# Cross attentions of a two-layer decoder: the second eight heads of each tile shifted and summed by VectorE, exponentiated by one ScalarE instruction

## Chip, cores and metric

The kernel runs on all 8 NeuronCores of one Trainium2 chip. Four sequences of 1024 tokens are split in halves, so each core owns 512 tokens; no core waits for another. The metric is the device time in microseconds of the slowest core, the median of several executions.

## What is computed

Two decoder layers of width 256. Each applies a mixer, a cross attention to a context of 77 tokens, and a feed-forward part, with a layer norm after each. The change touches the two cross attentions alone:

```python
# layer 0: 16 heads of 16, learned relative position bias
scores  = jnp.einsum('bhtd,bhsd->bhts', q, k) + bias          # 77 keys
weights = jax.nn.softmax(scores, axis=-1)
attn    = jnp.einsum('bhts,bhsd->bhtd', weights, v) ;  out = attn @ wo
# layer 1: 16 heads of 64, one null key in front: 78 keys
sim  = jnp.einsum('bhid,bhjd->bhij', l2norm(q)*q_scale, l2norm(k)*k_scale) * 8.0
attn = jax.nn.softmax(sim, axis=-1)
out  = layer_norm((attn @ v) @ Wout, g_out)
```

All of it is float32.

## The kernel before

A core's 512 tokens are four tiles (NB = 4) of 128 rows, one token to a partition. Everything after the first mixer is one block in which each engine runs a hand-written list in order; engines meet in semaphores. A helper (`Steps`) makes VectorE and ScalarE wait for the end of almost every instruction of their own before the next.

Both cross attentions use one class, `Attend`: `a0` for layer 0 (77 keys, with bias, `valued` = values already multiplied by the output matrix) and `a1` for layer 1 (78 keys, no bias, queries normalised by the factor `rq` of each row and head). A tile's scores are 16 heads x 80 columns. They are handled in two halves of eight heads (HS = 8, two PSUM banks each): half 0 in banks 0 and 1, half 1 in banks 2 and 3. Their steps:

- `scores` (L1503, TensorE): four matmuls for a half. They overwrite the scores of the tile before, so they wait for whoever read those last.
- `maxima` (VectorE): for the first two tiles of `a0` ("near", where the bias varies by position) it adds the bias into the SBUF buffer `sc` (L1551), takes the maximum of each head (L1552) and negates it (L1553). For the other two tiles of `a0` (the bias is one number a head, `far`), and for all of `a1`, it takes the maximum straight from PSUM (L1555) and works out the negative of it (L1557 and L1558, or L1560).
- `exp` (ScalarE): eight ACTIVATE instructions, one a head, each with the maximum as bias and the sum as accumulator (L1531); each is followed by an ACTIVATION_READ_ACCUMULATOR. A small copy (L1534) then signals `exped`.
- `normalise` (VectorE): reciprocal of the eight sums (L1565) and the product of all weights of the half with them (L1567), signal `weights`.
- `turn_weights` (L1512, TensorE): ten 128 x 128 transposes of a tile in three parts; the first part needs half 0 alone. `copy_weights` (L1539, ScalarE): three copies to `pT`. `weigh` (L1521, TensorE): ten products with `valued` into bank 7. `take` (L1572 or L1574, L1575, VectorE): adds the result to the residual (or copies it) and starts the layer norm's statistics.

The order of a tile b is written out: TensorE does the transposes of b, scores of b+2 half 0, six products of b, scores of b+2 half 1, the last four products. ScalarE does the exponentials of b+1 half 0, the copies of b, the exponentials of b+1 half 1. VectorE does:

```python
                    for b in range(NB):
                        if b == NB - 1:
                            between[0]()
                        self.normalise(dve, do, b, 0)
                        if b + 1 < NB:
                            self.maxima(dve, do, b + 1, 0)
                        if b == 0:
                            between[2]()
                        self.normalise(dve, do, b, 1)
                        if b + 1 < NB:
                            self.maxima(dve, do, b + 1, 1)
                        if b:
                            self.take(dve, do, b - 1)
```

`between[0]` is, in `a0`, the layer norm of tiles 0 and 1 (L237 to L252), and in `a1` the output norm of these tiles (`cross1_out`, up to L246). `between[2]` is, in `a0`, a copy of the layer 1 values from PSUM (L1684). After `a0` VectorE quantises the input of the feed-forward part (`ffn_in_dve`, L1741 and on), while GpSimd adds a bias to the same rows (L2346). The profile counts each float32 product or score matmul as two instructions (x8 for a half's scores, x12 for six products).

Of the kernel before, what the change touches and what calls it, by code (L numbers as in the profile page):

```python
# [18 lines left out]
ALU = mybir.AluOpType  # L19
ACT = mybir.ActivationFunctionType  # L20
X = mybir.AxisListType.X
# [69 lines left out]
def bc(ap, n):  # L91

    return ap.unsqueeze(len(ap.shape)).broadcast_to(list(ap.shape) + [n])
# [23 lines left out]
def decoder(nc, A, out):  # L117
    ctx = ExitStack()
    with ctx:
        def sb(name, shape, dt=F32, c=ctx):  # L120
            return c.enter_context(nc.sbuf_tensor(name, shape, dt))
# [1338 lines left out]
        def later_stages():  # L1460
# [17 lines left out]
            HS = XH // 2  # L1478

            parts = [(range(n, min(n + 4, KC)), -(-min((n + 4) * P, XH * KP) // (HS * KP))) for n in range(0, KC, 4)]  # L1480
            sc = sb("sc", [P, 2, XH, KP])
            mxs, nm, sums = (sb(n, [P, 2, XH]) for n in ("score_max", "minus_max", "exp_sums"))
# [3 lines left out]
            class Attend:  # L1486
# [8 lines left out]
                def near(self, b):  # L1495
                    return self.biased and b < NEAR

                def scores(self, pe, b, half):
                    if b:

                        pe.wait_ge(self.free if self.near(b - 1) else self.exped, 2 * b - 1 + half)
                    for bank, first, lhs, rhs in self.scores_of(b, half):
                        m = pe.matmul(PS[:, bank, first * KP:(first + 2) * KP], lhs, rhs, start=True, stop=True)  # L1503
                    m.then_inc(self.scored, 1)
# [20 lines left out]
                def exp(self, act, do, b, half):  # L1525

                    act.wait_ge(self.less_max, 2 * b + half + 1)
                    last = HS * half + HS - 1
                    for s in range(HS * half, last + 1):
                        src = sc[:, b % 2, s, 0:self.keys] if self.near(b) else PS[:, s // HB, s % HB * KP:s % HB * KP + self.keys]  # L1530
                        do(act.activation(sc[:, b % 2, s, 0:self.keys], src, ACT.Exp, bias=nm[:, b % 2, s:s + 1],  # L1531
                                          scale=1.0 if self.rq is None else self.rq[:, b, s:s + 1], accum_out=sums[:, b % 2, s:s + 1]), lag=HS - 1 if s < last else 0)

                    do(act.activation(spare[:, :], sums[:, b % 2, last:last + 1], ACT.Copy), self.exped)  # L1534
# [6 lines left out]
                def maxima(self, dve, do, b, half):  # L1541

                    h = slice(HS * half, HS * half + HS)
                    dst, mx, neg = sc[:, b % 2, h, 0:self.keys], mxs[:, b % 2, h], nm[:, b % 2, h]
                    src = PS[:, 2 * half:2 * half + 2, 0:HB * KP].rearrange("p n (h m) -> p n h m", m=KP)[:, :, :, 0:self.keys]
                    dve.wait_ge(self.scored, 2 * b + half + 1)
                    if b >= 2:

                        dve.wait_ge(self.turned, len(parts) * (b - 1))
                    if self.near(b):  # L1550
                        do(dve.tensor_tensor(dst.rearrange("p (n h) m -> p n h m", n=2), src, bias[:, b, h, :].rearrange("p (n h) m -> p n h m", n=2), ALU.add), self.free)  # L1551
                        do(dve.tensor_reduce(mx, dst, X, ALU.max))  # L1552
                        do(dve.tensor_scalar(neg, mx, -1.0, None, ALU.mult), self.less_max)  # L1553
                        return
                    do(dve.tensor_reduce(mx.rearrange("p (n h) -> p n h", n=2), src, X, ALU.max))  # L1555
                    if self.biased:
                        do(dve.tensor_tensor(mx, mx, far[:, h], ALU.add))  # L1557
                        do(dve.tensor_tensor(neg, far[:, h], mx, ALU.subtract), self.less_max)  # L1558
                    else:
                        do(dve.scalar_tensor_tensor(neg, mx, -1.0, self.rq[:, b, h], ALU.mult, ALU.mult), self.less_max)  # L1560

                def normalise(self, dve, do, b, half):
                    h = slice(HS * half, HS * half + HS)
                    dve.wait_ge(self.exped, 2 * b + half + 1)
                    do(dve.reciprocal(sums[:, b % 2, h], sums[:, b % 2, h]))  # L1565
                    v = sc[:, b % 2, h, 0:self.keys]
                    do(dve.tensor_tensor(v, v, bc(sums[:, b % 2, h], self.keys), ALU.mult), self.weights)  # L1567

                def take(self, dve, do, b):
# [844 lines left out]
        far = sb("far", [P, XH])  # L2414
# [47 lines left out]
        route(delta_sems[1:])  # L2462
        delta_sems[0].close()
        later_stages()


# [72 lines left out]
```

## Time and profile before

| | |
|---|---|
| median of 3 runs | 503.39 us (502.78 to 504.79) |
| the profiled execution, its own time | 506.81 us |
| its span on the slowest core (core 1) | 505.0 us |
| spans of the other cores | 498.3 to 503.0 us |
| busy: TensorE, VectorE, ScalarE, GpSimd | 81%, 64%, 46%, 13% |
| cross attention of layer 0, about | 228 to 286 us of the span |
| cross attention of layer 1, about | 404 to 460 us of the span |

The profile is of one execution, 3.4 us above the median; 1.8 us of its time lie outside the span. A busy share is a mean over stages with different limits, so the two attentions are read by themselves. In the chain that ended last TensorE holds 32% of the span, VectorE 12%, ScalarE 7%.

### The profile page before, as it was taken

The numbers are of one execution on the slowest core, as the hardware profiler recorded it, in microseconds if no ns is written. First come the engines' busy times: TensorE is split into PE (matmuls) and PEld (weight loads), VectorE is DVE, ScalarE is ACT, GpSimd is POOL, SyncE is SP. The second block draws the span as 40 slices with busy tenths as digits, with TensorE's granted clock in tenths as the row PEclk, the third lists the DMA queues.
The fourth block names the chain that finished last, engine by engine and source line by source line (L and its number), as shares of the span: only waits on it lengthen the run. The fifth ranks groups of instructions, "written<-read, shape, count | busy, mean of one in ns | idle before, by whom it ended". The sixth has DMA issues, their size and how long they took to land.

```text
span 505.0 us, 7185 instructions; the slowest of 8 cores (498.3 to 505.0 us)
## 1 busy us (share of the span) xinstructions
PE 410.9 (81%) x2393; PEld 326.9 (65%) x2393; DVE 322.8 (64%) x831; ACT 232.8 (46%) x639; POOL 64.0 (13%) x75
## 2 busy tenths in 40 slices
PE   2994489989988389967989889889999889895850
PEld 1463388889988235856568537668888778774520
DVE  0566668798997754484567898729430535577557
ACT  1556768765665114224278475222222454981200
POOL 6000149322205600000101100000000000001000
PEclk9977889999999579697879999999999987999595
DMA  7700000000005035635000040500000000000001
GB/s 202 236 19 3 0 1 1 3 0 1 2 2 167 0 70 116 174 77 172 2 1 3 0 166 2 167 0 2 0 2 0 0 1 0 3 0 1 1 0 42
DMA packets 22949, 20.70 MB, mean 41 GB/s; under 512 B 10635, under 2 KB 21400, under 8 KB 22400
## 3 DMA queue, kind: packets, MB, share of 16 engines
q1 hardware_dynamic: 22784, 20.23, 14.2%
q8 instruction: 19, 0.31, 0.2%
q0 software_dynamic: 128, 0.02, 0.2%
q14 instruction: 18, 0.15, 0.1%
HBM read 19.68 MB, written 0.56 MB: 40 GB/s over the span
## 4 chain that ended last, share of the span: by engine, by line
PE 32%; DVE 12%; ACT 7%; issue 3%; ACTq 0%; DVEq 0%
PE PS L1993 6%; PE PS L2000 5%; PE PS L1521 4%; ACT sc L1531 3%; PE PS L1503 3%; PE PS L2081 2%; PE PS L1957 2%; PE PS L2458 2%; PE PS L2073 1%; PE PS L294 1%; DVE sc L1567 1%; PE PS L1512 1%; PE PS L1634 1%; PE PS L1796 1%; PE PS L1971 1%
## 5 line engine op out<-in xcount | busy, mean ns | idle before, releaser
L1012 DVE SCALAR_TENSOR_TENSOR branch<-ywq,midw,branch 128x512 f32<-128x512 f32 x48 | 36.0, 816 | 0.1
L1993 PE MATMUL PS<-bias,bk 128*128 128x256 f32 x128 | 32.8, 381 | 1.5 <-ACT bias L300 1.5
L2000 PE MATMUL PS<-bv,xvw 128*128 128x256 f32 x128 | 32.5, 379 | 0.0
L2034 ACT ACTIVATE xvw<-PS 128x256 f32<-128x256 f32 x32 | 12.3, 384 | 40.8 <-PE PS L1993 40.7
L955 POOL COPY kT<-KU 128x512 f32<-128x512 f32 x24 | 18.5, 775 | 95.5 <-ACT KU L842 49.6
L1531 ACT ACTIVATE sc<-PS,minus_max,rq 128x78 f32<-128x78 f32 x64 | 25.7, 430 | 5.7 <-DVE minus_max L1560 5.5
L1993 PEld LDWEIGHTS PS<-bias,bk 128*128 128x128 f32 x128 | 24.0, 190 | 5.1 <-ACT bias L300 2.0
L2000 PEld LDWEIGHTS PS<-bv,xvw 128*128 128x128 f32 x128 | 24.3, 190 | 3.4
L2350 POOL TENSOR_TENSOR resid<-xa,bet 128x512 f32<-128x512 f32 x2 | 2.5, 1261 | 175.2 <-DVE xa L252 175.2
L1521 PE MATMUL PS<-xvw,pT 128*128 128x256 f32 x80 | 20.9, 418 | 0.2 <-ACT pT L1539 0.2
L1521 PEld LDWEIGHTS PS<-xvw,pT 128*128 128x128 f32 x80 | 16.2, 209 | 3.6 <-issue 1.2
L1521 PE MATMUL PS<-O,pT 128*128 128x256 f32 x80 | 18.3, 380 | 0.2 <-ACT pT L1539 0.2
L475 DVE SCALAR_TENSOR_TENSOR acckv<-rawkv,convw,acckv 128x512 f32<-128x512 f32 x24 | 16.1, 747 | 3.6 <-ACT acckv L442 3.5
L1503 PE MATMUL PS<-O,hidden 128*128 128x160 f32 x64 | 14.0, 386 | 3.3 <-ACT spare L1534 2.5
L2081 PE MATMUL PS<-xT,ywq 128*128 128x256 f32 x64 | 15.3, 387 | 1.5 <-ACT xT L300 1.5
L1521 PEld LDWEIGHTS PS<-O,pT 128*128 128x128 f32 x80 | 14.8, 190 | 2.2 <-issue 0.4
L1531 ACT ACTIVATE sc<-sc,minus_max 128x77 f32<-128x77 f32 x32 | 11.0, 347 | 11.0 <-DVE minus_max L1553 10.9
L300 ACT ACTIVATE xT<-PS 128x512 f32<-128x512 f32 x8 | 4.8, 597 | 23.6 <-PE PS L294 23.6
L1503 PEld LDWEIGHTS PS<-O,hidden 128*128 128x128 f32 x64 | 12.6, 255 | 4.5 <-ACT spare L1534 3.5
L681 PE MATMUL PS<-T_pre,kT 128*128 128x128 f32 x96 | 14.1, 292 | 1.7 <-DVE T_pre L1049 1.6
L2043 DVE TENSOR_TENSOR xb<-xa,PS 128x512 f32<-128x512 f32 x2 | 1.4, 688 | 21.9 <-PE PS L2000 21.9
L681 PE MATMUL PS<-T_own,kT 128*128 128x128 f32 x96 | 13.1, 279 | 2.4 <-DVE T_own L1049 2.4
(448 smaller groups left out, 1069.7 us busy)
## 6 DMA issues: line engine op xcount, KB each, us to landing
bk<-in_L_xattn_Wkv SPq DMA_DIRECT2D x1, 2048.0 KB
bv<-in_L_attn_k SPq DMA_DIRECT2D x1, 2048.0 KB, 13.1
bk<-in_L_attn_kT SPq DMA_DIRECT2D x1, 2048.0 KB, 9.1
bv<-in_L_attn_v SPq DMA_DIRECT2D x1, 2048.0 KB, 9.9
bias<-biasrow SPq DMA_DIRECT2D x16, 77.0 KB, 4.0
ywq<-in_L_ffn_w1T SPq DMA_DIRECT2D x1, 1024.0 KB, 7.3
ywo<-in_L_ffn_w2T SPq DMA_DIRECT2D x1, 1024.0 KB, 10.3
ywq<-in_L_xattn_Wq SPq DMA_DIRECT2D x1, 1024.0 KB, 6.8
```

The costliest lines, as they stand in the source:

```text
L475: do(dve.scalar_tensor_tensor(acc_of(o, own), raw_of(o, own, k), convw[:, o, k:k + 1], acc_of(o, own), ALU.mult, ALU.add), convd if k == K ...
L681: m = pe.matmul(PS[:, NB * own + 2 * j + 1, q * P:(q + 1) * P].rearrange("p (h n s) -> p h n s", h=2, s=s), KUsec[:, j, q * P:(q + 1) * P] ...
L955: do(pool.tensor_copy(KUsec[:, j, :].rearrange("p (h n s) -> p h n s", h=2 * H, s=LEVELS[n + 1]), seconds_of(all_heads(KU, own, j), LEVELS ...
L1012: do(dve.scalar_tensor_tensor(dst, v, by, dst, ALU.mult, ALU.add), br_r if job == len(taps) - 1 else None, lag=1)
L1503: m = pe.matmul(PS[:, bank, first * KP:(first + 2) * KP], lhs, rhs, start=True, stop=True)
L1521: m = pe.matmul(PS[:, 7, 0:D], pT[:, k, :], self.valued[:, k, :], start=k == 0, stop=k == KC - 1)
L1531: do(act.activation(sc[:, b % 2, s, 0:self.keys], src, ACT.Exp, bias=nm[:, b % 2, s:s + 1], scale=1.0 if self.rq is None else self.rq[:, b ...
L1957: pe.matmul(PS[:, bank, :], ident[:, :], fb1[:, 0:512], start=True, stop=True)
L1993: m = pe.matmul(PS[:, 4 + k % 2, 0:W], bk[:, c, n * P:(n + 1) * P], xsT[:, c, half * W:(half + 1) * W], start=c == 0, stop=c == ND - 1)
L2000: m = pe.matmul(PS[:, 6 * half + i, 0:D], gl[:, k % 3, i * P:(i + 1) * P], bv[:, n, :], start=n == 0, stop=n == BC - 1)
L2034: do(act.activation(gl[:, k % 3, :], PS[:, 4 + k % 2, 0:W], ACT.Gelu), b_g)
L2081: m = pe.matmul(PS[:, base + 1 + j % 3, o % 2 * W:(o % 2 + 1) * W], ywq[:, c, o * P:(o + 1) * P], xT[:, c, half * W:(half + 1) * W], start ...
```

## The change

For half 1 of each tile (`whole`), in both attentions:

- `maxima` always writes the scores to `sc`: with the bias or `far` added, or the factor `rq` multiplied in (one VectorE tensor_tensor from PSUM). It takes the maxima from `sc` and then subtracts them from all 8 x 77 (78) values in a second tensor_tensor. The small negation goes.
- `exp` is one ACTIVATE over the eight heads, in place in `sc`, with no bias and no accumulator. The seven other ACTIVATEs, the eight accumulator reads and the small copy go.
- `normalise` first sums the exponentials of each head with a tensor_reduce on VectorE.
- the scores of the next tile but one, half 1, wait for VectorE's first read of PSUM (`free`) and no longer for the exponentials.

Half 0 is as before, apart from how `free` is counted.

```diff
+                def whole(self, half):
+                    return half == 1
+
+                def freed(self, b, half):
+                    return sum(self.near(i) or self.whole(j) for i in range(b + 1) for j in range(2) if (i, j) <= (b, half))
+
                 def scores(self, pe, b, half):
-                    if b:
-
-                        pe.wait_ge(self.free if self.near(b - 1) else self.exped, 2 * b - 1 + half)
+                    if b and (self.near(b - 1) or self.whole(half)):
+                        pe.wait_ge(self.free, self.freed(b - 1, half))
+                    elif b:
+                        pe.wait_ge(self.exped, 2 * b - 1 + half)
...
                     act.wait_ge(self.less_max, 2 * b + half + 1)
+                    if self.whole(half):
+                        v = sc[:, b % 2, HS * half:HS * half + HS, 0:self.keys]
+                        do(act.activation(v, v, ACT.Exp), self.exped)
+                        return
...
                         do(dve.tensor_reduce(mx, dst, X, ALU.max))
+                        if self.whole(half):
+                            do(dve.tensor_tensor(dst, dst, bc(mx, self.keys), ALU.subtract), self.less_max)
+                            return
                         do(dve.tensor_scalar(neg, mx, -1.0, None, ALU.mult), self.less_max)
+                        return
+                    if self.whole(half):
+                        factor = far[:, h] if self.biased else self.rq[:, b, h]
+                        do(dve.tensor_tensor(dst.rearrange("p (n h) m -> p n h m", n=2), src, bc(factor, self.keys).rearrange("p (n h) m -> p n h m", n=2), ALU.add if self.biased else ALU.mult), self.free)
+                        do(dve.tensor_reduce(mx, dst, X, ALU.max))
+                        do(dve.tensor_tensor(dst, dst, bc(mx, self.keys), ALU.subtract), self.less_max)
                         return
...
                     dve.wait_ge(self.exped, 2 * b + half + 1)
+                    v = sc[:, b % 2, h, 0:self.keys]
+                    if self.whole(half):
+                        do(dve.tensor_reduce(sums[:, b % 2, h], v, X, ALU.add))
                     do(dve.reciprocal(sums[:, b % 2, h], sums[:, b % 2, h]))
-                    v = sc[:, b % 2, h, 0:self.keys]
                     do(dve.tensor_tensor(v, v, bc(sums[:, b % 2, h], self.keys), ALU.mult), self.weights)
```

## Rows read from the trace of the kernel before

**Rows 1.** Windows: busy us (x) of PE, PEld, DVE, ACT, POOL; granted clock; DMA.
```profile
256.00:279.00 23.00, 22.66 (x118) 18.16 (x118) 15.72 (x43) 17.38 (x94) 1.75 (x1) 0.87 0.01 1
424.70:459.00 34.30, 31.26 (x168) 27.53 (x167) 22.81 (x64) 26.18 (x114) 1.08 (x1) 0.94 0.01 1
```

**Rows 2.** Chain that ended last, layer 1: start us, us, what.
```profile
431.98 3.19 ACT sc L1531 x16
```

**Rows 3.** Waits, 404 to 460 us: total us, times, longest.
```profile
DVE exp_sums L1565 <- ACT spare L1534: 5.8, 3, 2.1
```

**Rows 4.** Timeline of ScalarE, layer 1: start us, us, instruction.
```profile
430.62 1.36 ACT L1539 ACTIVATE pT<-PS 128x512 f32<-128x512 f32 x3
...
439.06 1.36 ACT L1539 ACTIVATE pT<-PS 128x512 f32<-128x512 f32 x3
```

**Rows 5.** Timeline of ScalarE: two wide instructions from SBUF to SBUF.
```profile
414.90 0.63 ACT L2098 ACTIVATE resid<-hidden 128x512 f32<-128x512 f32 x1 [0.43 <-DVE hidden L2103]
290.37 1.06 ACT L1832 ACTIVATE hidden<-hidden 128x1024 f32<-128x1024 f32 x1 [0.30 <-DVE hidden L1860]
```

**Rows 6.** Timeline of VectorE, layer 0: start us, us, instruction, idle before.
```profile
253.87 0.80 DVE L1567 TENSOR_TENSOR sc<-sc,exp_sums 128x616 f32<-128x616 f32 x1
254.71 0.80 DVE L1551 TENSOR_TENSOR sc<-PS,bias 128x616 f32<-128x616 f32 x1
...
263.31 0.80 DVE L1555 TENSOR_REDUCE score_max<-PS 128x8 f32<-128x616 f32 x1 [2.44 <-PE PS L1503]
...
265.24 0.42 DVE L1574 TENSOR_TENSOR xb<-xa,PS 128x256 f32<-128x256 f32 x1 [0.73 <-PE PS L1521]
...
266.16 0.20 DVE L1565 RECIPROCAL exp_sums<-exp_sums 128x8 f32<-128x8 f32 x1
...
267.23 0.80 DVE L1555 TENSOR_REDUCE score_max<-PS 128x8 f32<-128x616 f32 x1
...
268.26 0.17 DVE L1558 TENSOR_TENSOR minus_max<-far,score_max 128x8 f32<-128x8 f32 x1
...
273.52 0.25 DVE L237 BATCH_NORM_AGGREGATE mv<-bst 128x2 f32<-128x6 f32 x2
...
276.04 0.20 DVE L1565 RECIPROCAL exp_sums<-exp_sums 128x8 f32<-128x8 f32 x1
...
277.41 1.44 DVE L1567 TENSOR_TENSOR sc<-sc,exp_sums 128x616 f32<-128x616 f32 x1
```

**Rows 7.** Timeline of TensorE, layer 0: transposes and first six products of tile 0.
```profile
254.82 1.35 PE L1512 MATMUL PS<-ident,sc 128*128 128x128 f32 x6 [2.53 <-DVE sc L1567]
...
257.47 4.99 PE L1521 MATMUL PS<-xvw,pT 128*128 128x256 f32 x12
```

**Rows 8.** Windows of 1 us, layer 0: granted TensorE clock is the third number from last.
```profile
255.00:256.00 1.00, 1.00 (x6) 0.77 (x4) 0.97 (x2) 0.86 (x3) 0.00 (x0) 0.50 0.03 8
...
261.00:262.00 1.00, 1.00 (x4) 0.80 (x3) 0.00 (x0) 1.00 (x8) 0.00 (x0) 0.58 0.00 0
```

**Rows 9.** Timeline of GpSimd at the end of layer 0's attention.
```profile
276.44 1.75 POOL L2346 TENSOR_TENSOR resid<-xa,fb 128x512 f32<-128x512 f32 x1 [35.22 <-DVE xa L252]
```

**Rows 10.** Timeline of VectorE, layer 1.
```profile
424.88 0.20 DVE L1565 RECIPROCAL exp_sums<-exp_sums 128x8 f32<-128x8 f32 x1
...
447.99 0.25 DVE L237 BATCH_NORM_AGGREGATE mv<-bst 128x2 f32<-128x6 f32 x2
...
451.44 0.20 DVE L1565 RECIPROCAL exp_sums<-exp_sums 128x8 f32<-128x8 f32 x1
...
452.75 0.81 DVE L1567 TENSOR_TENSOR sc<-sc,exp_sums 128x624 f32<-128x624 f32 x1
```

**Rows 11.** Timeline of TensorE, layer 1: products, and idle before half 1's scores.
```profile
431.83 2.75 PE L1521 MATMUL PS<-O,pT 128*128 128x256 f32 x12
435.44 1.35 PE L1503 MATMUL PS<-O,hidden 128*128 128x160 f32 x8 [0.86 <-ACT spare L1534]
...
443.88 1.35 PE L1503 MATMUL PS<-O,hidden 128*128 128x160 f32 x8 [0.59 <-ACT spare L1534]
```

## Prediction, made before the changed kernel was run

> **What bounds the kernel now.** I read the windows of the two tile loops first, then the chain that ended last inside them, then the waits, then each engine's timeline, because the 81% of TensorE is a mean over all stages. In the loop of layer 0 TensorE is busy 22.66 of 23.00 us, ScalarE 17.38, VectorE 15.72; in that of layer 1 it is 31.26 of 34.30, 26.18 and 22.81 [rows 1]. So VectorE has 7 to 11 us of idle time and ScalarE less, but TensorE has the least.
>
> Layer 1 shows what the change aims at. The chain that ended last runs through ScalarE's heads [rows 2]; VectorE stands idle 5.8 us in three waits for them [rows 3], TensorE 0.86 and 0.59 us before the scores of half 1 [rows 11]. From the copies of tile 0 to those of tile 1 ScalarE takes 439.06 - 430.62 = 8.44 us and does nothing else than the copies, 1.36 us, and two sets of eight heads, so (8.44 - 1.36) / 2 = 3.54 us each [rows 4]: there ScalarE sets the pace. TensorE is close behind: from one half 1 to the next it takes 443.88 - 435.44 = 8.44 us too, and without the wait of 0.59 it would take 7.85 [rows 11]. So 0.6 to 0.9 us a tile is there, in the two tiles that still have scores to make. Then comes a block on VectorE that needs no weights, the output norm, from 447.99 to 451.44, and only behind it the weights of the last tile; they are done at 453.56 [rows 10].
>
> Layer 0 is not like that. VectorE's maximum of tile 2, half 1, waits 2.44 us for TensorE [rows 6], which is busy and runs at half its clock: the granted clock is 0.50 from 255 to about 261.8 (in the last window 0.58, so full for the last sixth of it) [rows 8], after 2.53 us without work [rows 7], and twelve products take 4.99 us [rows 7], 0.41 each, where twelve in layer 1 take 2.75, or 0.22 each [rows 11]. Here ScalarE is late nowhere until the last tile.
>
> **The change, part by part.** *ScalarE.* Eight heads cost 3.54 us. One ACTIVATE over 8 x 77 = 616 elements lies between the 512 and 1024 of [rows 5]: 0.63 + 104/512 x (1.06 - 0.63) = 0.72 us, bounds 0.63 and 1.06. It is an estimate, but its size decides nothing, as the next lines show. ScalarE gets 2.8 us back a tile, and its tile falls from 8.44 to 5.6 us.
>
> *VectorE.* The first product or addition from PSUM is priced by the bias addition, 0.80, the maximum and the new sum by the maximum from PSUM, 0.80, the subtraction by the product with the reciprocals, 0.80 [rows 6]. With the hand-over to the next instruction each takes 0.835 (253.87 to 254.71). `maxima` of a half so takes 2.50 us, against 1.87 in a near tile (two such and 0.20 for the small one), 1.23 in a far one (267.23 to 268.43 and the hand-over) and 1.04 in layer 1 (one and 0.20); `normalise` of half 1 takes 1.91 in place of 1.07. That is 1.5 us a tile in layer 0's near tiles, 2.1 in its far ones, 2.3 in layer 1. In the first tile of each attention `maxima` runs in idle time (VectorE waits more than 0.65 us behind it in either) and costs nothing.
>
> *The wait.* The scores of half 1 no longer wait for the exponentials. That frees the two waits of [rows 11] in layer 1; in layer 0 TensorE has 0.34 us of idle time in all [rows 1].
>
> *Layer 0, summed.* The weights of tile 0, half 1, come 0.84 later than 254.67, so TensorE's transposes start at 255.65 and not at 254.82, and all that follows is 0.83 later. How much of it reaches the scores of tile 2, half 1, hangs on the clock. If the rise comes the same time behind the restart, they are 0.83 late and VectorE takes them at s = 264.15. If it comes at the same place of the span, 261.8, the products have run 3.45 us at 0.41 us (8.4 of 12), the rest 0.8, and s = 263.45, against 263.31 [rows 6]. From there VectorE is never kept waiting: maxima 2.50, take 0.92 (265.24 to 266.16), normalise 1.07 (266.16 to 267.23), maxima 1.23, normalise 1.91, maxima 2.50, take 0.92, layer norm 2.52 (273.52 to 276.04), normalise 1.07 and 1.87, in all 16.5 us [rows 6]. TensorE's next scores of half 1 come 20 products (4.3), ten transposes (1.1) and two sets of scores (1.5) after the last, 6.9 us, and are wanted after 7.6; ScalarE's last exponential is ready 0.8 us behind the last maxima, s + 10.9, and wanted at s + 14.6. So the last weights are done at 279.95 or 280.65, against 277.41 + 1.44 = 278.85: +1.1 or +1.8. All that follows is tied to them: transposes, copies, the squares of the feed-forward part, take, and VectorE's quantising start behind them as before. I take the middle, +1.45, as the rows don't tell the two apart.
>
> The Trainium skill (TensorE: Matmul & The Clock Gate, Part 1: The HAM clock gate) says that the monitor observes freely and isn't restarted by the work. By that rule the rise stays at its place and layer 0 costs 1.1; the total would be 504.2.
>
> Before the change one product took 1.44 us in place of 0.80 [rows 6], beside GpSimd's addition from 276.44 to 278.19 [rows 9]. It is the only such one of 16. In the changed kernel the addition comes right behind the first product of tile 3 and takes some 1.1 us from its end; VectorE meanwhile has the sum and the reciprocal, 1.07 us, so I count nothing; if the pair meets again it is +0.6. The Trainium skill (GPSIMD Engine Reference, 1. Specifications) has GpSimd's SBUF interfaces shared with VectorE instructions that have two SBUF inputs. By it the sum, with one input, is free of this, the subtraction isn't; the first would put nothing on the total, a meeting 0.6.
>
> *Layer 1, summed.* VectorE starts at 424.88 [rows 10] in both: normalise 1.08, maxima 1.04, normalise 1.92, maxima 2.52 end at 431.44 (the same instructions with 624 elements, 0.81 each). Then 1.08 + 1.01 + 1.92 to 435.45. The scores of tile 2, half 1, follow products that end at 431.83 + 2.75 = 434.5 [rows 11] and take about 1.1, so VectorE has them at 435.7. Maxima, take, normalise, maxima, normalise: 2.52 + 0.92 + 1.08 + 1.01 + 1.92 = 443.1. TensorE's next half 1 comes its 7.85 us later, 443.5. Maxima and take end at 446.95, 1.0 before the 447.99 of now. Then the output norm, 3.45, and the two normalise, 1.08 and 1.88: 453.35 against 452.75 + 0.81 = 453.56 [rows 10]. So -0.2: ScalarE's 2.8 us a tile turn into 1.0 us and 0.84 of that goes to the last sum. Bounds: -0.8, if TensorE never delays VectorE (back to back it would be 0.6 earlier), and +0.84, if the earlier start doesn't come and the sum is bare.
>
> *Total.* +1.45 - 0.2 = +1.25 us. The span of 505.0 becomes 506.2, the profiled time of 506.81 becomes 508.1; on the median of 503.39 it is **504.6**.
>
> **Rivals.** *A. VectorE's additions hide and ScalarE's relief counts.* For it: 7 and 11 us of VectorE's idle time [rows 1]. Then layer 0 pays only the last sum, 0.84, less the 0.64 that the long product gives back, +0.2; layer 1 gains 0.8. That is -0.6, or 502.8. Against it: the idle time lies before the scores, not behind them.
>
> *B. Slower: the clock stays down longer in layer 0.* The restart falls 0.83 us later into the stretch at half clock, so this stretch holds less work. If the rise comes late, the products run at 0.41 to their end, 258.35 + 4.95 = 263.3, and the scores behind them take twice the 0.75 that lies between the products' end and VectorE's start at full clock: s = 264.85, +2.5 us. With the pair of VectorE and GpSimd meeting as well, 0.6, less 0.2 of layer 1: +2.9, or 506.3. It decides once the clock is at 0.50 still at 263.
>
> *C and D. A stretch of half clock more, or fewer, behind layer 0.* All of layer 1's work starts about 1.4 us later after the same waits. One stretch like that of layer 0 lasts 6.8 us [rows 7, 8] and costs up to half, 3.3 us: 507.9, or 501.3. For it: the cores do the same work and their mean clocks and spans differ. Against it: most stretches follow from the order of the work, which stays.
>
> That the change doesn't do what it says can hardly be: the instructions go and come as written.
>
> **How the numbers follow.** Forecast 504.6: 0.55. A: 0.12. B: 0.16. C: 0.09. D: 0.08. A measurement of this kernel tells some 0.5% from no change, 2.5 us, so same is 500.9 to 505.9. The forecast lies inside, 0.05 of it above; A inside but for 0.01; B beyond for 0.12; C all beyond; D below for 0.06. Faster 0.07, same 0.67, slower 0.26. The range 501.9 to 506.9 leaves out C, most of D, a little of B.
>
> **What would show it.** VectorE's three new instructions of 0.80 us each; a single ACTIVATE of 0.7 us; the waits before the scores of half 1 in layer 1 gone. In layer 0 transposes of tile 0 at +0.8 us and last weights 1.1 to 1.8 us later relative to the first normalise; no idle time of VectorE between the scores of tile 2 and the layer norm. In layer 1 from the first normalise to the last weights 28.5 us in place of 28.7, and ScalarE idle before its heads. I am wrong if the last weights of layer 0 move under 0.5 or over 2.5 us, if ScalarE still holds the chain in layer 1, or if a stretch between the attentions changes by over 1 us.

## The result, and the profile after the change

The changed kernel takes 509.95 us as the median of 12 runs, beside 503.91 us for the kernel before in 12 runs on the same chip: a ratio of 1.0094, with a 95% interval from 1.0063 to 1.0125. That is slower, by nearly 5 us, and above the range of 501.9 to 506.9. Some executions of either kernel have a die at a lower clock throughout (on chip 6 below all but one); the comparisons leave them out (so the ratio is not that of the two medians), and stretches are read from the other cores. The profiled execution took 508.61 us, with a span of 506.8 us on its slowest core, core 2.

The page of the changed kernel, its busy times and its chain by engine:

```profile
PE 411.4 (81%) x2393; PEld 326.7 (64%) x2393; DVE 337.9 (67%) x843; ACT 213.0 (42%) x511; POOL 64.2 (13%) x75
PE 31%; DVE 16%; ACT 5%; issue 3%; DVEq 0%; ACTq 0%
```

ScalarE gave up four points of busy share and VectorE took three; in the chain that ended last VectorE rose from 12% to 16% and ScalarE fell from 7% to 5%. So far the change did what it says. Next, layer 0. The timeline of VectorE on core 2 (start us, us, instruction, idle before) answers to [rows 6]:

```profile
247.38 0.19 DVE L1588 RECIPROCAL exp_sums<-exp_sums 128x8 f32<-128x8 f32 x1
...
255.54 0.80 DVE L1565 TENSOR_TENSOR sc<-sc,score_max 128x616 f32<-128x616 f32 x1
...
262.14 0.80 DVE L1571 TENSOR_TENSOR sc<-PS,far 128x616 f32<-128x616 f32 x1 [1.59 <-PE PS L1510]
...
277.84 0.80 DVE L1589 TENSOR_TENSOR sc<-sc,exp_sums 128x616 f32<-128x616 f32 x1
```

Each new instruction takes 0.80 us. From tile 2's scores at 262.14 VectorE stands nowhere until the last weights at 277.84 + 0.80 = 278.64: a list of 16.50 us. From the first reciprocal to there it is 31.26 us, against 29.8 on the slowest core of before.

In layer 1 the chain that ended last (start us, us, what), core 2, answers to [rows 2]:

```profile
428.28 3.30 ACT sc L1542 x16
431.58 0.02 issue
431.61 0.21 ACT spare L1545
431.82 0.04 issue
431.86 1.35 PE PS L1510 x8
433.22 2.59 PE PS L1528 x12
435.81 1.09 PE PS L1510 x8
436.89 1.73 PE PS L1528 x8
438.62 1.09 PE PS L1519 x10
439.71 1.09 PE PS L1510 x8
440.80 2.59 PE PS L1528 x12
443.39 1.10 PE PS L1510 x8
```

After the heads of tile 1, half 0, ScalarE is gone from the chain. TensorE carries it without a gap from 431.86 to 444.49. The timeline of ScalarE and that of TensorE on the same core show what became of [rows 4] and [rows 11]:

```profile
431.84 1.36 ACT L1550 ACTIVATE pT<-PS 128x512 f32<-128x512 f32 x3
433.07 0.74 ACT L1537 ACTIVATE sc<-sc 128x624 f32<-128x624 f32 x1
...
439.15 1.36 ACT L1550 ACTIVATE pT<-PS 128x512 f32<-128x512 f32 x3 [0.78 <-PE PS L1519]
```

```profile
435.64 1.25 PE L1510 MATMUL PS<-O,hidden 128*128 128x160 f32 x8
...
443.23 1.25 PE L1510 MATMUL PS<-O,hidden 128*128 128x160 f32 x8
```

Eight heads are now one ACTIVATE of 0.74 us, the copies of the next tile wait for TensorE, and the scores of half 1 follow each other after 7.59 us with no idle time before them (8.44 before). The waits of all engines from 404 to 460 us no longer hold the row of [rows 3]; what VectorE waits for is TensorE's scores, 1.4 us in two waits, of which the 1.0 lies in the first tile, ahead of the loop:

```profile
DVE sc L1571 <- PE PS L1510: 1.4, 2, 1.0
```

So both attentions look as forecast, and the loss is elsewhere. To find it I cut the span of each core, by VectorE's timeline, into stretches: **loop 0**, from the first reciprocal to the last weights of layer 0; **bank**, from the first sum of layer 0's feed-forward input to the first maximum of layer 1; **loop 1**, from the first reciprocal to the last weights of layer 1; and **tail**, from there to VectorE's last instruction, some 3 us ahead of the span's end. **Head 1** lies between bank and loop 1. The stretch called bank holds two parts: the rest of the feed-forward part, and, from some 50 us on, TensorE's products with the bank (`bk` and `bv`).

| us | loop 0 | bank | head 1 | loop 1 | tail |
|---|---|---|---|---|---|
| before, six cores | 29.5 | 127.8 | 16.9 | 30.1 | 48.0 |
| before, cores 1 and 6 | 29.8 | 127.6 | 17.4 | 28.7 | 48.8 |
| after, cores 0 and 1 | 30.8 | 129.5 | 17.4 | 28.3 | 48.8 |

(The tail of 48.0 is that of four of the six cores; cores 2 and 3 have 49.3 and 48.8, with a granted clock of 0.81 from 477 us on.)

The bank stretch is 1.7 us longer, in a part of the program that the change doesn't touch. TensorE's timeline there on core 0, of the kernel before and then of the changed one:

```profile
327.30 0.66 PE L294 MATMUL PS<-ident,bias 128*128 128x128 f32 x4 [0.90 <-DVE bias L1986]
328.70 1.99 PE L1993 MATMUL PS<-bias,bk 128*128 128x256 f32 x8 [0.75 <-ACT bias L300]
```

```profile
326.07 0.66 PE L294 MATMUL PS<-ident,bias 128*128 128x128 f32 x4 [0.90 <-DVE bias L2008]
327.47 3.37 PE L2015 MATMUL PS<-bias,bk 128*128 128x256 f32 x8 [0.75 <-ACT bias L300]
```

The same two gaps of TensorE, 0.90 and 0.75 us, then the same eight products: 1.99 us before, 3.37 after. The windows of 1 us say why (us, busy PE, PEld, DVE, ACT, POOL, granted TensorE clock, DMA), core 0 of before and of after:

```profile
329.00:330.00 1.00, 1.00 (x6) 0.87 (x5) 0.69 (x2) 0.07 (x1) 0.00 (x0) 1.00 0.00 0
```

```profile
328.00:329.00 1.00, 1.00 (x4) 0.74 (x3) 0.45 (x2) 0.00 (x0) 0.00 (x0) 0.50 0.00 0
329.00:330.00 1.00, 1.00 (x4) 0.82 (x3) 0.00 (x0) 0.38 (x1) 0.00 (x0) 0.50 0.00 0
330.00:331.00 1.00, 1.00 (x3) 0.79 (x3) 0.00 (x0) 0.06 (x1) 0.00 (x0) 0.50 0.00 0
331.00:332.00 1.00, 1.00 (x5) 0.86 (x4) 0.00 (x0) 0.32 (x1) 0.00 (x0) 0.83 0.00 0
```

For 3.4 us the granted clock is at the lower of TensorE's two levels, 1.2 GHz, and these 3.4 us hold the work of 1.7. In the changed kernel's profile all eight cores have this stretch at this place of the work, and in the profile of before none has it.

The cores also differ ahead of the change. Core 2, the slowest of the changed kernel's profile, comes to its first reciprocal of layer 0 at 247.38 us and core 0 at 244.30; that is most of the 3.4 us by which core 2 ends later. It has a granted clock of 0.81 in most of the time from 24.6 to 39.8 us. In the profile of before, core 1 is the slowest, and it is late in the same way: 249.04 against 242.5 to 246.8 on the other cores.

### The profile page after: what moved, and what is told of

The parts are those of the page before. It is cut to its first block, busy times and chain, and to the rows that moved or that the text cites. A ratio compares the mean times of both kernels' runs of the same rounds, so it can differ in the third digit from the quotient of the medians.

```text
span 506.8 us, 7069 instructions; the slowest of 8 cores (502.1 to 506.8 us)
## 1 busy us (share of the span) xinstructions
PE 411.4 (81%) x2393; PEld 326.7 (64%) x2393; DVE 337.9 (67%) x843; ACT 213.0 (42%) x511; POOL 64.2 (13%) x75
## 4 chain that ended last, share of the span: by engine, by line
PE 31%; DVE 16%; ACT 5%; issue 3%; DVEq 0%; ACTq 0%
PE PS L2015 6%; PE PS L2022 6%; PE PS L1528 3%; PE PS L1510 3%; PE PS L2103 2%; PE PS L1979 2%; PE PS L2480 2%; DVE sc L1589 1%; ACT sc L1542 1%; PE PS L294 1%; PE PS L2095 1%; PE PS L1519 1%; PE PS L1656 1%; PE PS L1818 1%; PE PS L1993 1%
## 5 line engine op out<-in xcount | busy, mean ns | idle before, releaser
L2015 PEld LDWEIGHTS PS<-bias,bk 128*128 128x128 f32 x128 | 24.6, 195 | 5.3 <-ACT bias L300 2.0
L1550 ACT ACTIVATE pT<-PS 128x512 f32<-128x512 f32 (+1 forms) x24 | 11.2, 526 | 17.6 <-PE PS L1519 17.5
L1519 PE MATMUL PS<-ident,sc 128*128 128x128 f32 x80 | 11.6, 287 | 7.3 <-DVE sc L1589 7.3
L1542 ACT ACTIVATE sc<-PS,minus_max,rq 128x78 f32<-128x78 f32 x32 | 12.8, 419 | 7.9 <-DVE minus_max L1580 7.8
L1519 PEld LDWEIGHTS PS<-ident,sc 128*128 128x128 f32 x80 | 9.6, 148 | 9.1 <-DVE sc L1589 5.1
L663 PE MATMUL PS<-ident,qT 128*128 128x128 f32 x96 | 14.9, 279 | 0.0
```

What stands on the lines that cost most here:

```text
L663: m = pe.transpose(PS[:, NB * own + 2 * j, q * P:(q + 1) * P], Tsec[:, j, q * P:(q + 1) * P], ident[:, :])
L1519: m = pe.transpose(PS[:, 4 + n, k % 4 * P:(k % 4 + 1) * P], sc[:, b % 2, :, :].rearrange("p h m -> p (h m)")[:, k * P:(k + 1) * P], ident[ ...
L2015: m = pe.matmul(PS[:, 4 + k % 2, 0:W], bk[:, c, n * P:(n + 1) * P], xsT[:, c, half * W:(half + 1) * W], start=c == 0, stop=c == ND - 1)
```

## The experiments

Each edit below is made to the changed kernel, unless "before" is said. Kernels that are compared ran on one chip, with the kernel before beside them. "Mean span" stands for the median span of all cores whose mean granted clock was at least 0.8945, over all executions of a kernel on one chip, and "lower cores" for the number of those between 0.87 and 0.8945.

### Each layer alone

Layer 1 alone has this edit, layer 0 alone the same without the `not`:

```diff
 def whole(self, half):
-    return half == 1
+    return half == 1 and not self.biased
```

> The change in layer 1's attention alone, layer 0's as before. My theory has two parts: VectorE's added work makes layer 0's attention 1.4 us longer, and being that much later puts a stretch of half TensorE clock into the start of the bank stage (327.9 to 331.3 us on core 0 of the changed kernel), which costs another 1.7. Then without the layer 0 part both are gone: first sum-product of layer 0 to last weights 29.4 us as before, feed-forward start to layer 1's first maximum 127.8 us as before, layer 1's tile loop 28.3 us in place of 28.7 to 30.1, and the whole 0.5 to 1.5 us faster than before. Rival (layer 1's part itself is what costs): 2 us or more slower than before.

> The change in layer 0's attention alone. My theory: everything that is lost is lost here: layer 0's tile loop 30.8 us in place of 29.4, feed-forward start to layer 1 129.5 in place of 127.8, and the whole 3 to 5 us slower than before, 0.5 to 1.5 slower than with both parts. Rival (both parts are needed for the loss, or the loss is chance of the clock): within 1.5 us of before.

| us | loop 0 | bank | head 1 | loop 1 | tail |
|---|---|---|---|---|---|
| layer 1 alone | 29.45 | 127.8 | 16.85 | 29.2 | 48.5 |
| layer 0 alone | 30.80 | 129.5 | 17.4 or 17.0 | 28.7 or 30.2 | 48.6 or 48.0 |

Layer 0 alone brings both of its own 1.35 us and the longer bank stretch, in 8 of 8 cores; layer 1 alone brings neither. The ratio of layer 0 alone is 1.0064 (1.0041 to 1.0087), its mean span 502.7 us against 500.4 of before on that chip. Layer 1 alone is a gain: its stretches, from the first reciprocal of layer 0 to VectorE's last instruction, sum to 0.5 us less than before. Its mean span is 498.9, 1.5 below before, but on chip 2, where both ran again, it is 500.35 against 500.7, 0.35 below, so the 0.5 of the stretches is the figure to keep. But the time is that of the slowest core, and there it was 505.4 against 503.05, since 8 of its 36 cores were lower cores, at 503.6; neither layer 0 alone (0 of 46) nor before (0 of 62) had one. Windows of 2 us on core 0 with layer 1 alone:

```profile
434.00:436.00 2.00, 2.00 (x9) 1.69 (x8) 1.90 (x4) 0.51 (x4) 0.00 (x0) 0.81 0.00 0
436.00:438.00 2.00, 2.00 (x11) 1.84 (x10) 1.34 (x3) 2.00 (x13) 0.00 (x0) 0.81 0.01 4
```

From 432.1 to 487.2 us this core's granted clock is 0.81, between the two levels, but for a stretch of 0.50 from 459.9 to 476.9, such as every core has near there. (After 487.2 it is 0.50 to the end, as on every core.) Cores 1, 4 and 5 are like it. Their loop 1 takes 30.1 to 30.5 us, against 29.2 on the other four, and their tail 51.2 to 51.6, against 48.5. The same window on core 0 with layer 0 alone:

```profile
434.00:436.00 2.00, 2.00 (x17) 1.90 (x16) 1.24 (x4) 1.86 (x7) 0.00 (x0) 1.00 0.00 0
```

### Is it the lateness, or the change?

To the kernel before I added two VectorE maxima of the width of half a tile, whose result nobody reads, ahead of layer 0's layer norm. To the changed kernel I gave one filler more for TensorE, at the place where it waits 0.90 us, just ahead of the first products with the bank.

```diff
+idle = sb("idle", [P, HS])
...
+def later():
+    for _ in range(2):
+        do(dve.tensor_reduce(idle[:, :], sc[:, 0, 0:HS, 0:MEM], X, ALU.max))
+    layer_norm(dve, do, xa, xb, x2_r, tiles_of(0), False)
...
```

```diff
-keep_going(pe, 5, 3)
+keep_going(pe, 5, 4)
```

> The kernel before with two maxima over 8 x 77 elements into a scratch tile, on VectorE ahead of layer 0's layer norm of tiles 0 and 1: some 1.6 us of delay with nothing of the change in it. If the stretch of half clock at the start of the bank stage comes from being later alone, it shows here too in most cores (feed-forward start to layer 1's first maximum 129 us or more in place of 127.8), and the kernel is 3 to 4 us slower than before. If it comes from something else in the change (less work on ScalarE, other gaps of TensorE), that stretch stays out, 127.8, and the kernel is 1.6 us slower.

> The changed kernel with one more filler product (two instructions, 0.87 us) on TensorE behind the product with the Gram matrix, ahead of the bank stage, where TensorE stands idle 0.90 us with nothing to do. If that gap is what lets the clock fall at 327.9, the fall is gone: feed-forward start to layer 1's first maximum 127.8 us, 1.7 us less than in the changed kernel, which comes to 1.5 to 2 us faster than it. If the fall is fed by the second gap (0.75 us, waiting for the copy) or by earlier ones, 129.5 stays and the time is the changed kernel's.

The delay worked: loop 0 took 31.1 us. The bank stretch took 129.5 us in one of six cores, and 126.8 in the other five: 1.0 less than before, as the half clock that lies over its end at 402 us now starts with its end (403.1 and 403.2 on core 0). So being later by about as much does not bring the stretch of half clock everywhere; it can bring it. The places differ a little: with loop 0 at 31.1 us and not 30.8, the gaps fall some 0.3 us later than in the changed kernel. Its ratio was 1.0072 (1.0049 to 1.0095).

The filler took it away. TensorE's timeline on core 0, with filler:

```profile
325.52 0.66 PE L294 MATMUL PS<-ident,bias 128*128 128x128 f32 x4
326.92 2.00 PE L2015 MATMUL PS<-bias,bk 128*128 128x256 f32 x8 [0.74 <-ACT bias L300]
```

The gap of 0.90 is gone, the eight products take 2.00 us again, and the bank stretch takes 126.8 us: less than before, as the half clock that lies over its end at 402 us before the change is gone too. The mean span is 499.4, 1.0 below before. What held this back in the time was again the lower cores: 20 of 34, at 503.8.

### The same question from the other side

The same two maxima ahead of the layer norm went into the changed kernel, and the filler into the kernel before:

```diff
-keep_going(pe, 5, 3)
+keep_going(pe, 5, 4)
```

> The changed kernel with two maxima over 8 x 77 elements into a scratch tile on VectorE, ahead of layer 0's layer norm of tiles 0 and 1: 1.7 us more work in the list that bounds layer 0. If the stretch of half clock at the start of the bank stage is a matter of where TensorE's gaps of 0.9 and 0.8 us fall against the clock's steps, being 1.7 us later moves them again and it goes in most cores: layer 0's loop 32.5 in place of 30.8, but feed-forward start to layer 1's first maximum 126.8 to 127.8 in place of 129.5, and the total the same as the changed kernel's within 1 us. If the change itself brings the stretch, 129.5 stays and the total is 1.7 us longer.

> The kernel before with the one filler product more. It had no stretch of half clock at the start of the bank stage, so nothing is to be gained there: 127.8 as before. But in the changed kernel the filler also took away the stretch of 3.4 us at the first queries of layer 1 (403 to 406 us), worth 1.0 us; if it does so here, 126.8 and 0.2% faster than before.

> The changed kernel with the filler product, for its time (it had one undisturbed measurement). Layer 0's loop 30.8, then 126.8, and 1.5 to 2.7 us faster than the changed kernel, about equal to before (0.999 to 1.002), if the clock stays above 0.81 in layer 1; 1.005 if it doesn't.

The changed kernel with 1.65 us of useless work added has loop 0 at 32.45 us and a bank stretch of 128.3, on cores 0, 1, 6 and 7 (32.94 for loop 0 on core 0): the half clock at the first products with the bank is gone, and 1.65 us of work cost 0.4 us in the two stretches together. The bank stretch stays 0.5 us above the 127.8 of before. The stretch of half clock that the changed kernel has at 283.5 us lies at 276.9 to 280.3 here, on core 0; that it makes the 0.5 is not shown. TensorE's timeline, core 0, after the same gaps:

```profile
327.97 0.66 PE L294 MATMUL PS<-ident,bias 128*128 128x128 f32 x4 [0.90 <-DVE bias L2014]
329.37 1.99 PE L2021 MATMUL PS<-bias,bk 128*128 128x256 f32 x8 [0.75 <-ACT bias L300]
```

The filler in the kernel before changed nothing in the bank stretch (127.8), so the gain of 1.0 us at 402 us that was held possible did not come. The changed kernel with it had 126.8 once more, in all eight cores, with 2 lower cores of 24. Mean spans on this chip, 6, are 500.0 us before, 502.9 for the changed kernel made later, 499.8 for the kernel before with the filler and 499.5 for the changed kernel with it. The same gaps of 0.90 and 0.75 us bring the stretch in one kernel and not in the other, so it is the moment at which they fall that decides, and the change of layer 0 moves it to a bad one.

### Where the gain of layer 1 comes from, and the last tile

The first edit lets the scores of half 1 wait for the exponentials again, where `maxima` reads PSUM for a far tile or for layer 1. The second leaves the last tile as before, in both layers; a further kernel adds `and not self.biased` to it, which leaves layer 0 as before too.

```diff
-if b and (self.near(b - 1) or self.whole(half)):
+if b and self.near(b - 1):
```

```diff
-def whole(self, half):
-    return half == 1
+def whole(self, b, half):
+    return half == 1 and b < NB - 1
...
```

(Every call of `whole` passes `b` too.)

> The changed kernel once more, beside the others of this group. Layer 0's tile loop 30.8 us, feed-forward start to layer 1's first maximum 129.5 us, layer 1's tile loop 28.3 us, as in its first profile: these are to be fixed figures of the kernel, the same in all undisturbed cores. Slower than before by 2.5 to 5 us. Rival (chance of one profile): the 129.5 isn't there in some of the cores, or the total is within 1.5 us of before.

> The changed kernel in which the scores of half 1, where they waited for the exponentials before, do so again. Since the one exponential is done long before TensorE comes to these scores (432.6 against 434.4 by my working), the wait should find it done: layer 0's loop 30.8 and layer 1's 28.3 us as in the changed kernel, same time. Rival (the early release is what gains in layer 1): layer 1's loop 0.5 to 1.5 us longer.

> The change in tiles 0 to 2 of both attentions; the last tile, half 1, as before (eight heads on ScalarE, sums from its accumulator). My theory: the loss in layer 0 lies in VectorE's unbroken list behind the scores of tile 2, of which the last tile's maxima (1.27 us more than before) and sum (0.84) are 2.1 us; without them the last weights come at 28.9 to 29.2 us of the loop, about as before (29.4), and in layer 1 2 us earlier (26.3 to 26.8 in place of 28.3). The whole then is 1 to 3 us faster than before if no stretch of half clock is added at the bank stage's start, and equal to before with it. Rival (ScalarE's eight heads are late again in the last tile): layer 1's loop stays above 28 us.

> The change in layer 1's attention alone and there in tiles 0 to 2. Everything up to layer 1 as before (29.4, 127.8). Layer 1's first maximum to last weights 44.0 us in place of 46.0 with the last tile changed too, and of 46.1 to 47.2 before. By VectorE's and TensorE's lists 2 to 3 us faster than before. Rival: TensorE, denser now in this loop, meets a granted clock of 0.81 from here to the end, as it did in four cores of the kernel with all of layer 1 changed; then these cores lose 3 to 4 us in the stages behind and the slowest core is no faster than before.

| chip 13 | loop 0 | bank | loop 1 | mean span | ratio (95%) |
|---|---|---|---|---|---|
| before | 29.5 | 127.8 | 30.1 | 500.9 | |
| the change again | 30.80 | 129.5 | 28.33 | 503.3 | 1.0038 (1.0022 to 1.0054) |
| with the wait for the exponentials | 30.80 | 129.5 | 28.33 | 503.7 | 1.0051 (1.0034 to 1.0068) |
| not the last tile | 29.77 | 127.95 | 28.39 | 500.5 | 0.9999 (0.9989 to 1.0010) |
| layer 1 alone, not its last tile | 29.4 | 127.8 | 27.54 | 498.2 | 0.9953 (0.9936 to 0.9969) |

On this chip the changed kernel has 1 lower core of 44, and its ratio of 1.0038 is what the stretches give: the sum of +1.3 and +1.7, less 1.8, with +0.5 of head 1 and +0.8 of the tail, is +2.5, and the mean span rose by 2.4. The new wait, for VectorE's first read and not for the exponentials, is worth nothing: loop 1 is 28.33 us with either, on the cores where the half clock lies alike. (In either kernel two or three cores have 29.23, and a head and tail shorter by 0.7 together.) So the gain is that of ScalarE's relief.

Without the last tile the sum isn't bare at the end of either loop. In layer 1 the two kernels to compare are those with layer 1 changed alone, as their half clock lies alike: loop 1 falls from 29.16 to 27.54 us, by 1.6. With both layers changed it does not fall at all (28.33 and 28.39): without the last tile a stretch of half clock of 6.8 us lies at 397.3 to 404.2 us, on core 0, and two of 3.4 us lie over the start of loop 1 and in it. Core 2 of that profile has the half clock as with layer 1 alone, and there loop 1 takes 27.58. So what the last tile is worth hangs on the half clock too. In layer 0 loop 0 fell by 1.03, and came to 29.77 where I had expected 28.9 to 29.2. VectorE's and GpSimd's timelines, core 0, show the difference:

```profile
270.50 1.45 DVE L1589 TENSOR_TENSOR sc<-sc,exp_sums 128x616 f32<-128x616 f32 x1
```

```profile
269.55 1.74 POOL L2368 TENSOR_TENSOR resid<-xa,fb 128x512 f32<-128x512 f32 x1 [35.19 <-DVE xa L252]
```

The product beside GpSimd's addition takes 1.45 us again and not 0.80, in all eight cores. So the pair of [rows 6] and [rows 9] costs 0.65 us when the last product starts while the addition runs. In the full change it starts as the addition ends, and takes 0.80.

The last row beats both kernels; its time is 501.8 us against 503.9 before. With the filler added:

```diff
-    return half == 1
+    return half == 1 and b < NB - 1 and not self.biased
...
-keep_going(pe, 5, 3)
+keep_going(pe, 5, 4)
```

> Layer 1's tiles 0 to 2 changed alone (the fastest so far, 0.9953 of before), with the filler product. If the filler takes away the stretch at 403 us, 126.8 and 1 us faster than without it, 0.993 of before. Rival: TensorE, then denser in layer 1's attention, meets the granted clock of 0.81 from about 433 us on, as four cores each of two kernels did, and the slowest core is 3 us slower, no better than before.

The stretches are the same (29.47, 127.8, 27.54): the filler gives nothing where the stretch of half clock isn't there. The mean span is 498.0 against 500.0 of before, and 6 of 24 cores were lower cores, at 503.5.

### Counting the cores at a lower clock

The first measurement had 41 lower cores of 96 (median 505.5, the others 503.4), and the repeat 1 of 44, with the same program. So four of the kernels ran again, unedited, on chip 2. (Two expectations count from a clock of 0.86 on, hence 9 of 37 and 1 of 55 where the table has 8 of 36 and 0 of 54.)

> The changed kernel on another chip, to count cores whose mean granted clock lies under 0.8945 though the die is undisturbed: 41 of 96 in its first measurement (1.0094 of before), 1 of 44 in its second (1.0038). Theory: a granted clock of 0.81 from about 433 us to the end, which the denser layer 1 attention brings on some chips; then such cores are 3 to 5 us longer than the others and the ratio follows their number: 1.004 with none, 1.008 to 1.010 with a third. Rival: the first ratio was of that one measurement, and here there are next to none.

> Layer 1 alone changed, in all tiles, on the same chip. If layer 1's denser loop is what brings the clock of 0.81, it has such cores where the changed kernel has them (9 of 37 in its first measurement); its other cores are 2 us shorter than before. Rival (it is layer 0's part): none.

> Layer 0 alone changed, on the same chip. By the theory no core under 0.8945 (0 of 46 in its first measurement), and 1.0045 of before. Rival: as many as the changed kernel has.

> Layer 1 changed in tiles 0 to 2 alone, on the same chip: 0.994 to 0.996 of before as in its first measurement (1 of 55 such cores), if the last tile's eight heads on ScalarE leave TensorE enough idle time; 1.000 or more, if 0.81 comes here too.

| lower cores | first | chip 12 | chip 13 | chip 6 | chip 2 |
|---|---|---|---|---|---|
| before | | 0 of 62 | 2 of 130 | 0 of 24 | 0 of 54 |
| layer 0 alone | | 0 of 46 | | | 0 of 48 |
| layer 1 alone | | 8 of 36 | | | 4 of 40 |
| layer 1 alone, not last tile | | | 0 of 54 | | 8 of 46 |
| the same and filler | | | | 6 of 24 | |
| both layers, not last tile | | | 0 of 86 | | |
| the change | 41 of 96 | | 1 of 44 | | 5 of 48 |
| the change, waiting for the exponentials | | | 2 of 28 | | |
| the change and filler | | 20 of 34 | | 2 of 24 | |
| the change made later | | | | 0 of 16 | |
| before made later; with filler | | 1 of 50 | | 0 of 24 | |

On chip 2 they cost about what they did on chip 12: in the changed kernel the lower cores take 506.6 us, the others 503.0. The other cores there repeat the split of the change: mean spans are 500.7 us before, 503.25 with layer 0 alone, 500.35 with layer 1 alone and 497.75 with layer 1 alone but for its last tile. In this last kernel's profile cores 0 and 1 are lower cores (tail 51.2 us and over). Windows of 2 us, core 0:

```profile
434.00:436.00 2.00, 2.00 (x10) 1.68 (x9) 1.90 (x4) 0.95 (x5) 0.00 (x0) 0.81 0.00 0
```

The kernels with layer 1 changed show lower cores on most chips; before and layer 0 alone have 2 in 364. In the profiles of these later runs they come in pairs of neighbours (0 and 1, 4 and 5, 6 and 7); in the first measurement many stand alone, and they take 2.1 us more than the others and not 3.6 to 5.1. How many the kernel before had on the first chip is not on record. What sets them off on one chip and not on another, these runs don't tell.

## Why the prediction was wrong

**What held.** *VectorE's price.* Forecast were 0.80 us for each new instruction, a list of 16.5 us behind tile 2's scores and no idle time in it; measured were 0.80 and 16.50. ScalarE's one ACTIVATE was put at 0.72 and took 0.74. *Layer 0* was put at +1.45 us; it is +1.44 on core 2 against core 1 of before, and +1.35 from 29.45 to 30.80 in the run of layer 0 alone. Rivals A (it hides) and B (the clock rises later) are out. The rise on core 2 came 12.8 us behind the first reciprocal, as on core 1 of before (261.8 - 249.0): it stayed at its place. The Trainium skill (TensorE: Matmul & The Clock Gate, Part 1: The HAM clock gate) has a monitor that observes freely and isn't restarted by the work. By this rise the trace agrees with it. The end of the range that goes with this was +1.1; the 0.25 to 0.35 beyond it are TensorE's, whose products began 0.99 us late (256.80 - 247.38 against 257.47 - 249.04) where 0.83 was counted, and whose scores came 0.49 late to VectorE (262.14 - 247.38 against 263.31 - 249.04) where this case gave 0.14. So the forecast of 1.45, the middle of two cases, met the measured figure in part by luck. *The meeting with GpSimd* stayed away, as said, and the run without the last tile priced it.

**Loop 1** was put at 28.5 us, with TensorE once the one that delays VectorE; it took 28.3, with waits of 0.32 and 0.13 us for TensorE. ScalarE left the chain. The step back was the base: I took core 1's 28.7 for the loop of before, as it was the one profiled core that I had read, where six cores of eight took 30.1 with their stretch of half clock (426.2 to 433.0 on core 0) inside the loop. Taken from the first maximum to VectorE's last instruction, four of these six cores needed 95.0 us (the other two lose 0.8 and 1.3 us more in the tail) and the changed ones 94.5, so layer 1 gives 0.5 us, not 0.2.

**The step that failed** is the one that gave rival C, a stretch of half clock more behind layer 0, a chance of 0.09, with the reason that "most stretches follow from the order of the work, which stays". The order stayed and the stretches did not. The lateness of 1.35 us put one on TensorE's first products with the bank, in every core, at a price of 1.7 us and not of the 3.3 allowed for (the new stretch is 3.4 us long, half of the 6.8 that I had taken from layer 0). The run of layer 0 alone, the filler and the added work show that it comes with the moment and goes with it. The sum is +1.35 for layer 0, +1.7 for this and -0.5 for layer 1, or +2.55, and the mean span on chip 13 rose by 2.4; there the ratio of 1.0038 lies inside the 0.5% that the prediction called no change. The prediction's own sign of being wrong, a stretch between the attentions that changes by over 1 us, came. (Its total by the end of +1.1 should read 504.3 and not 504.2.)

**What I had not in view at all** is the rest, from 1.0038 to 1.0094, and it is what put the time outside the range: with +2.55 us alone the median of 503.39 would have become 505.9. The prediction summed one core's list and put at nothing, without a reason, that pairs of cores run at another granted clock and set the time of the slowest, though the profile of before has 0.81 on four cores. As the time is that of the slowest of eight cores, a pair at +3 us sets it, and later runs have such pairs, with a granted clock of 0.81 from about 433 us on. That lower cores made the first measurement's ratio is inferred from their count and their median span (41 of 96, +2.1 us). That they were of the kind with 0.81 from 433 us on is not shown: the one profile of that measurement has 0.81 on cores 4 and 5 at 371 and 390 us, on 6 and 7 at 345 and 370, on 2 to 7 within 24 to 40 us, and none from 433 on. Its slowest cores, 2 and 3, are 3 us late already before the change's first instruction. In the profile of before it is on cores 0 and 1 from 23 to 38 us and on cores 2 and 3 from 477 to 486 us. So the cause of this part stays open: whether the change causes these stretches, or only meets them more often, the runs don't tell.

## What to carry to other kernels

Idle time ahead of the work that an engine waits for is not room for more work behind it: split the list at the waits, and price each piece by itself. Where TensorE's clock falls and rises along the span, a shift of one microsecond in untouched code can gain or cost a stretch of 3.4 us at half clock, so look at every stretch on all cores, of both kernels, before a difference of 0.5% is put down to the edit. And a change that is right in one of two like stages can be wrong in the other: here the last tile and all of layer 0 were better left alone.

## What the runs showed that I had not expected

- The stretches of granted clock 0.50 fall at nearly the same places of the work in all eight cores; after a delay of 1.35 us one more appears (327.9 to 331.3 us on core 0), after 3.0 us it is gone again (the changed kernel made later: bank 128.3 us), and in the changed kernel filling one gap of 0.90 us removes it and the one at 403 us. In the kernel before, the same filler leaves the one there where it was (399.1 to 402.5 us on core 0).
- Another new stretch, 283.5 to 287.0 us on core 0, costs nothing, as nothing waits for TensorE there. In the window of 284 to 285 it works at 0.50:

```profile
284.00:285.00 1.00, 1.00 (x4) 0.35 (x3) 0.93 (x4) 0.00 (x0) 0.00 (x0) 0.50 0.00 0
```

- A granted clock of 0.81 from 433 to about 487 us (but for the stretch of 0.50 within it), on pairs of cores, with loop 1 longer by 0.9 to 1.4 us and the tail by 2.7 to 3.1, with layer 1 alone.
- One VectorE product of two SBUF inputs takes 1.45 us in place of 0.80 beside one GpSimd addition of 1.74 us: in the kernel before and in the one without the last tile, and 1.51 in the kernel before made later. In all three it ends some 0.66 us behind the addition (276.35 against 275.70 us, 271.95 against 271.29, and 275.51 against 274.85, on core 0). The new sum, which has one SBUF input, takes 0.79 us beside the same addition (273.28 us on core 0 of the changed kernel), and so does not wait.
